# Local cross-attention on one core: totals of the weights on GpSimd, the last pair by tile, two residuals through TensorE

## The chip, the cores and the metric

The kernel runs on one core of one Trainium2 chip. The metric is device time in microseconds (us) from the launch to the last store; the tables give the median of the timed runs. The core has five engines with a program each, which meet only at semaphores: TensorE (PE; its weight loads are listed as PEld), VectorE (DVE), ScalarE (ACT), GpSimd (POOL), and SyncE (SP), which issues DMAs here.

## The reference, cut to what matters

```
q   = rmsnorm(x, gamma_q) @ Wq.T                    # x: 2048 tokens x 256
k,v = rmsnorm(ctx, gamma_kv) @ Wk.T, ... @ Wv.T     # ctx: 1601 rows x 256
mask   = |key position - index of the token| <= 1   # three neighbours; index < 64 here
scores = q . k / sqrt(16)                           # 16 heads of 16
w      = square(relu(scores)) where mask, else 0
out    = (w / max(sum of w, 1e-6)) @ v
y      = x + out @ Wo.T
```

## The kernel before, in words

The 2048 tokens are 16 tiles of 128 (tokens on the partitions), handled in eight **pairs** of tiles, 0 to 7 (LAST is 7). For each pair TensorE projects `q` (`project_q`, L928), picks the three key rows of each token by a matmul of a one-hot matrix with a table of keys (`pick_keys`, into `ps_k`, L906), and later the three value rows in the same way (`pick_values`, into `ps_v`). VectorE multiplies keys and queries (`multiply_keys`, tile `prod`, L626) and sums them by head (`sum_heads`, tile `score`, L642). ScalarE clips and squares the scores (`weigh`, tiles `positive` and `weight`). VectorE adds the weights of the three neighbours (`sum_weights`, tile `total`, L649). GpSimd bounds the totals from below by a term that stands for the RMS norm of the token (`add_eps` and `bound_total`, tiles `bound_eps` and `total_b`, L786 and L796), VectorE inverts them (`invert_total`, tile `inverse`, L656), GpSimd scales the weights (`normalise`, tile `weight_n`, L777), and VectorE multiplies the picked values with them (`weigh_pair`, tile `wv`, L666). GpSimd adds the three neighbours' products (`sum_two` and `sum_third`, L803 and L809), TensorE transposes the result (`turn`, into `ps_t`), ScalarE copies it (`copy_turned`, tile `o_t`), TensorE multiplies with the output weights (`project_out`, into `ps_qy`, L981), ScalarE copies that to `y_sb` (`copy_y`), GpSimd adds the input x (`add_x`, into `xs`, L813), and SyncE stores the pair.

The squares of x, on which the bound rests, come from ScalarE too (`squares`, sixteen instructions of L413). The two last pairs end tile by tile, in the order (6,0), (7,0), (6,1), (7,1): `weigh_late`, `sum_two_late`, `turn_late`, `project_out_late`, and VectorE adds x itself from PSUM (L736). Pairs 5 and 7 skip GpSimd's additions: TensorE adds their three products while it transposes them.

Nothing is scheduled by a tool. On each engine the order of the calls in the program is the order in which they run, and an instruction at the head of an engine that waits for a semaphore holds all that stand behind it. Before the pairs there is a stage that makes the tables: the keys' table from the first half of `wkv`, the values' table from the second half (`project_rows` with `v_table`, L879, waits for the load of that half, `in_v`; then `rows` on ScalarE and GpSimd, `shift_rows` on TensorE). TensorE runs some matmuls without use there (`stay_awake`). The one-hot matrix of pairs 4 to 7 is made by GpSimd in one instruction of 1024 columns (L771). All loads go through SyncE's queue, one behind the other, apart from two small ones.

## Time and profile before

| | us |
|---|---|
| median of three timed runs (66.54 to 67.25) | 67.22 |
| time of the profiled execution | 65.57 |
| its span, first to last instruction | 63.8 |
| VectorE busy | 49.4 (78%) |
| TensorE matmuls busy | 55.8 (88%) |
| GpSimd busy | 40.0 (63%) |
| ScalarE busy | 30.2 (47%) |

The profiled execution lies outside the timed runs, 1.65 us under their median. Times of steps are from its trace and count from the start of its span. Busy matmuls overlap, so TensorE's share says less than the share of the others.

### The profile page before, as it was taken

The numbers are of one execution on the slowest core, as the hardware profiler recorded it, in microseconds if no ns is written. First come the engines' busy times: TensorE is split into PE (matmuls) and PEld (weight loads), VectorE is DVE, ScalarE is ACT, GpSimd is POOL, SyncE is SP. The second block draws the span as 40 slices with busy tenths as digits, with TensorE's granted clock in tenths as the row PEclk, the third lists the DMA queues.
The fourth block names the chain that finished last, engine by engine and source line by source line (L and its number), as shares of the span: only waits on it lengthen the run. The fifth ranks groups of instructions, "written<-read, shape, count | busy, mean of one in ns | idle before, by whom it ended". The sixth has DMA issues, their size and how long they took to land. (4 is left out here: it accounts for less than half of the span.)

```text
span 63.8 us, 1005 instructions
## 1 busy us (share of the span) xinstructions
PE 55.8 (88%) x283; PEld 43.9 (69%) x283; DVE 49.4 (78%) x60; ACT 30.2 (47%) x89; POOL 40.0 (63%) x68
## 2 busy tenths in 40 slices
PE   3999898995999997959969999999999998999900
PEld 2654776872786885648848987878787977588700
DVE  4243709999639999999999999998999979933220
ACT  0937432186298783093087618863308181136100
POOL 5700507207956333039999999899999457999700
DMA  0497999999999500000000000310002600002794
GB/s 0 96 325 220 243 249 361 336 339 379 367 349 360 206 22 0 0 0 0 0 0 0 0 0 0 114 51 5 10 0 74 242 14 0 5 0 73 251 339 159
DMA packets 7254, 8.27 MB, mean 130 GB/s; under 512 B 704, under 2 KB 6096, under 8 KB 7248
## 3 DMA queue, kind: packets, MB, share of 16 engines
q1 hardware_dynamic: 6784, 7.90, 38.5%
q10 hardware_dynamic: 464, 0.31, 1.5%
q8 instruction: 2, 0.03, 0.2%
q14 instruction: 4, 0.03, 0.2%
HBM read 6.11 MB, written 2.10 MB: 129 GB/s over the span
## 5 line engine op out<-in xcount | busy, mean ns | idle before, releaser
L928 PE MATMUL ps_qy<-wq,xt 128*128 128x256 f32 x60 | 14.5, 383 | 0.9 <-ACT q L419 0.6
L642 DVE TENSOR_REDUCE score<-prod 128x96 f32<-128x1536 f32 x8 | 13.9, 1732 | 0.1
L928 PEld LDWEIGHTS ps_qy<-wq,xt 128*128 128x128 f32 x60 | 11.1, 189 | 3.1 <-issue 1.7
L666 DVE TENSOR_TENSOR wv<-ps_v,weight_n 128x1536 f32<-128x1536 f32 (+1 forms) x8 | 12.3, 1535 | 0.1
L626 DVE TENSOR_TENSOR prod<-ps_k,q 128x1536 f32<-128x1536 f32 x7 | 12.2, 1738 | 0.1
L981 PE MATMUL ps_qy<-wo,o_t 128*128 128x256 f32 x48 | 11.6, 384 | 0.3 <-ACT y_sb L429 0.3
L981 PEld LDWEIGHTS ps_qy<-wo,o_t 128*128 128x128 f32 x48 | 8.7, 190 | 2.2 <-ACT o_t L424 0.8
L906 PE MATMUL ps_k<-table,onehot 128*128 128x512 f32 (+1 forms) x34 | 8.8, 377 | 0.4 <-DVE prod L626 0.3
L813 POOL TENSOR_TENSOR xs<-xs,y_sb 128x512 f32<-128x512 f32 x6 | 7.5, 1275 | 0.1
L906 PE MATMUL ps_v<-table,onehot 128*128 128x512 f32 (+1 forms) x28 | 6.9, 368 | 0.7 <-DVE wv L666 0.7
L906 PEld LDWEIGHTS ps_k<-table,onehot 128*128 128x128 f32 x34 | 5.6, 189 | 1.8 <-issue 0.9
L419 ACT ACTIVATE q<-ps_qy 128x512 f32<-128x512 f32 x7 | 4.2, 594 | 5.8 <-PE ps_qy L928 5.8
L777 POOL TENSOR_TENSOR weight_n<-weight,inverse 128x96 f32<-128x96 f32 x8 | 3.1, 391 | 6.0 <-DVE inverse L656 6.0
L413 ACT ACTIVATE x_sq<-xs 128x256 f32<-128x256 f32 x16 | 6.6, 411 | 0.3
L796 POOL TENSOR_SCALAR total_b<-total,bound_eps 128x16 f32<-128x16 f32 x16 | 4.9, 319 | 2.9 <-DVE total L649 2.4
L809 POOL TENSOR_TENSOR wv<-wv 128x512 f32<-128x512 f32 x5 | 6.4, 1276 | 0.3
L803 POOL TENSOR_TENSOR wv<-wv 128x512 f32<-128x512 f32 x5 | 6.4, 1280 | 0.2 <-DVE wv L666 0.2
L964 PE MATMUL ps_t<-ident,wv 128*128 128x128 f32 x44 | 6.3, 277 | 0.0
L424 ACT ACTIVATE o_t<-ps_t 128x512 f32<-128x512 f32 x6 | 3.6, 593 | 5.7 <-PE ps_t L964 5.7
L964 PEld LDWEIGHTS ps_t<-ident,wv 128*128 128x128 f32 x44 | 5.0, 141 | 1.3 <-POOL wv L809 0.5
L429 ACT ACTIVATE y_sb<-ps_qy 128x512 f32<-128x512 f32 x6 | 3.6, 594 | 4.3 <-PE ps_qy L981 3.2
L906 PEld LDWEIGHTS ps_v<-table,onehot 128*128 128x128 f32 x28 | 4.4, 189 | 1.6 <-DVE wv L666 1.1
(80 smaller groups left out, 69.1 us busy)
## 6 DMA issues: line engine op xcount, KB each, us to landing
xs<-x SPq DMA_DIRECT2D x4, 512.0 KB, 10.8
xt<-x_t SPq DMA_DIRECT2D x3, 512.0 KB, 9.0
y<-xs SPq DMA_DIRECT2D x6, 256.0 KB, 2.1
wkv<-wkv_t SPq DMA_DIRECT2D x2, 256.0 KB, 6.6
xt<-x_t SPq DMA_DIRECT2D x2, 256.0 KB, 4.6
index_all<-index_row SPq DMA_DIRECT2D x1, 512.0 KB, 9.0
wq<-wq_t SPq DMA_DIRECT2D x1, 256.0 KB, 3.3
index_all<-index_row SPq DMA_DIRECT2D x1, 256.0 KB, 6.2
```

The source lines that it names most:

```text
L413: nc.scalar.activation(x_sq[:], xs[:, n], ACT.Square, scale=SQUARE_SCALE, accum_out=bound[:, n:n + 1]).then_inc(bound_ready, 1)
L626: nc.vector.tensor_tensor(prod[:].rearrange(by_pair, a=2, j=NEIGHBOURS), ps_k[:].rearrange(by_pair, a=2, j=NEIGHBOURS), q[:, p % Q_HELD].u ...
L642: nc.vector.tensor_reduce(score[:, p % 2], prod[:].rearrange("p (n d) -> p n d", d=HD), AX_X, ALU.add).then_inc(scored, 1)
L666: return nc.vector.tensor_tensor(wv[:, p % 2, at].rearrange("p (n d) -> p n d", d=HD), values_bank(p)[:, at].rearrange("p (n d) -> p n d", ...
L796: nc.gpsimd.tensor_scalar(total_b[:, at], total[:, at], bound_eps[:, 2 * p + a:2 * p + a + 1], None, ALU.max).then_inc(bounded, 1)
L803: nc.gpsimd.tensor_tensor(w[:, :, 0], w[:, :, 0], w[:, :, 1], ALU.add).then_inc(half_summed, 1)
L809: nc.gpsimd.tensor_tensor(w[:, :, 0], w[:, :, 0], w[:, :, 2], ALU.add).then_inc(summed, 1)
L813: nc.gpsimd.tensor_tensor(xs[:, 2 * p:2 * p + 2], xs[:, 2 * p:2 * p + 2], y_sb[:, p % 2], ALU.add).then_inc(finished, 1)
L906: last = nc.tensor.matmul(ps[:, at:end], onehots[:, a * P:(a + 1) * P], rows_of[:, kv, at - a * ND:end - a * ND], start=True, stop=True)
L928: last = nc.tensor.matmul(to, xt[:, c, at + a * P:at + (a + 1) * P], wq[:, c], start=c == 0, stop=c == C - 1)
L964: last = nc.tensor.matmul(to[:, c], w[:, a, j, c * P:(c + 1) * P], ident[:], start=j == 0, stop=j == count - 1, is_transpose=True)
L981: last = nc.tensor.matmul(to, o_t[:, p % 2, c, a * P:(a + 1) * P], wo[:, c], start=c == 0, stop=c == C - 1)
```

## The change

1. `sum_weights` of pairs 0 to 6 leaves VectorE (one reduction of 128x32 from 128x96) and becomes two additions of 128x32 on GpSimd.
2. The last pair is scored, weighed, totalled, bounded, inverted and normalised by tile (`sum_heads_last`, `weigh_last`, `sum_weights_last`, `bound_last`, `invert_last`, `normalise_last`); its totals stay on VectorE.
3. For pairs 0 and 1 `project_out` first multiplies x with the identity into the same PSUM tile; ScalarE then copies the sum straight into `xs`, from which it is stored. `add_x` of these pairs is gone from GpSimd.
4. For pair 5 VectorE adds x itself from PSUM (`finish_fifth`); `copy_y` and `add_x` of that pair are gone, and its store moves ahead of those of pairs 3 and 4.
5. The one-hot matrix of pairs 4 to 7 is made in two instructions of 512 columns, after the first totals; `add_eps` is called apart from `bound_total`, and the squares of all pairs come earlier on ScalarE.
6. The orders on the four engines are written anew; q has four buffers instead of three. On VectorE the first test of `beyond` stands before the norm, `value_load` behind it; the matmuls without use are cut differently (two of 256 columns, three of 64, later two of 128, where three of 256 stood), and the sum of the context's squares is taken with 64 columns instead of one. The fourth late transpose goes to another bank, and one wait before `project_out_late(1)` is gone.

```diff
+    ADDED_BY_TENSOR = 2
...
             def store(p):
-                sp.wait_ge(finished, p + 1)
+                if p < ADDED_BY_TENSOR:
+                    sp.wait_ge(y_copied, p + 1)
+                else:
+                    sp.wait_ge(finished, p - ADDED_BY_TENSOR + 1)
...
             def copy_y(p):
                 act.wait_ge(y_ready, p + 1)
-                wait_for(act, finished, p - 1)
-                nc.scalar.activation(y_sb[:, p % 2], ps_qy[:], ACT.Copy).then_inc(y_copied, 1)
+                if p < ADDED_BY_TENSOR:
+                    nc.scalar.activation(xs[:, 2 * p:2 * p + 2], ps_qy[:], ACT.Copy).then_inc(y_copied, 1)
+                else:
+                    wait_for(act, finished, p - ADDED_BY_TENSOR - 1)
+                    nc.scalar.activation(y_sb[:, p % 2], ps_qy[:], ACT.Copy).then_inc(y_copied, 1)
...
+            def sum_heads_last(a):
+
+                dve.wait_ge(multiplied, PAIRS)
+                dve.wait_ge(clipped, LAST - 1)
+                at = slice(a * NH // 2, (a + 1) * NH // 2)
+                nc.vector.tensor_reduce(score[:, LAST % 2, at], prod[:, a * ND:(a + 1) * ND].rearrange("p (n d) -> p n d", d=HD),
+                                        AX_X, ALU.add).then_inc(late_scored, 1)
...
+            def finish_fifth():
+
+                dve.wait_ge(y_ready, LAST - 1)
+                at = slice(2 * (LAST - 2), 2 * (LAST - 1))
+                nc.vector.tensor_tensor(xs[:, at], xs[:, at], ps_qy[:], ALU.add).then_inc(fifth_finished, 1)
...
             multiply_keys(1)
-            sum_weights(0)
             sum_heads(1)
...
+            def sum_weights(p):
+
+                pool.wait_ge(weighed, p + 1)
+                wait_for(pool, bounded, 2 * p)
+                w = weight[:, p % 2].rearrange("p (a j h) -> p a j h", a=2, j=NEIGHBOURS)
+                to = total[:].rearrange("p (a h) -> p a h", a=2)
+                nc.gpsimd.tensor_tensor(to, w[:, :, 0], w[:, :, 1], ALU.add).then_inc(half_totalled, 1)
+                pool.wait_ge(half_totalled, p + 1)
+                nc.gpsimd.tensor_tensor(to, to, w[:, :, 2], ALU.add).then_inc(totalled, 1)
...
             def project_out_tile(p, a, to):
+                add_x = p < ADDED_BY_TENSOR
+                if add_x:
+                    nc.tensor.matmul(to, ident[:], xs[:, 2 * p + a], start=True, stop=False)
                 for c in range(C):
                     last = nc.tensor.matmul(to, o_t[:, p % 2, c, a * P:(a + 1) * P], wo[:, c],
-                                            start=c == 0, stop=c == C - 1)
+                                            start=c == 0 and not add_x, stop=c == C - 1)
...
             project_out_late(0)
             turn_late(2)
-            pe.wait_ge(late_v_weighed, 4)
             project_out_late(1)
```

**GpSimd, from the one-hot matrix to the first scaled weights.** `bound_eps` is `add_eps`, `total` with 128x32 the new additions, `weight_n` is `normalise`, `rows` the rounding rest of the values' table. Before:

```order
L768 TENSOR_SCALAR onehot<-index_all,key 128x512 [waits in_index]
L771 TENSOR_SCALAR onehot<-index_all,key 128x1024 [waits in_index_rest]
L786 TENSOR_SCALAR bound_eps<-bound 128x2 [waits bound_ready]
L796 TENSOR_SCALAR total_b<-total,bound_eps 128x16 [waits eps_added,totalled]
L796 TENSOR_SCALAR total_b<-total,bound_eps 128x16
L777 TENSOR_TENSOR weight_n<-weight,inverse 128x96 [waits inverted]
L837 TENSOR_TENSOR rows<-wv,rows 66x256 [waits scaled_v_ready,v_rounded]
```

Now:

```order
L823 TENSOR_SCALAR onehot<-index_all,key 128x512 [waits in_index]
L842 TENSOR_SCALAR bound_eps<-bound 128x2 [waits bound_ready]
L851 TENSOR_TENSOR total<-weight 128x32 [waits weighed]
L853 TENSOR_TENSOR total<-total,weight 128x32 [waits half_totalled]
L862 TENSOR_SCALAR total_b<-total,bound_eps 128x16 [waits eps_added,totalled]
L862 TENSOR_SCALAR total_b<-total,bound_eps 128x16
L842 TENSOR_SCALAR bound_eps<-bound 128x2 [waits bound_ready]
L920 TENSOR_TENSOR rows<-wv,rows 66x256 [waits scaled_v_ready,v_rounded]
L851 TENSOR_TENSOR total<-weight 128x32 [waits bounded,weighed]
L853 TENSOR_TENSOR total<-total,weight 128x32 [waits half_totalled]
L833 TENSOR_TENSOR weight_n<-weight,inverse 128x96 [waits inverted]
```

The bounding of pair 0 no longer stands behind the 1024 columns, and the scaling of pair 0 now stands behind the values' rounding rest and the totals of pair 1.

**VectorE, from the last product to the late weighing.** Rows with `far_v` and the branches around them are not run with these indices. Before:

```order
L626 TENSOR_TENSOR prod<-ps_k,q 128x1536 [waits scored,q_copied,k_picked]
L649 TENSOR_REDUCE total<-weight 128x32 [waits bounded,weighed]
L642 TENSOR_REDUCE score<-prod 128x96 [waits clipped,multiplied]
L656 RECIPROCAL inverse<-total_b 128x32 [waits normalised,bounded]
L649 TENSOR_REDUCE total<-weight 128x32 [waits bounded,weighed]
L606 COMPARE_AND_BRANCH
L609 TENSOR_TENSOR ps_v<-ps_v,far_v 128x1536 [waits v_picked]
L606 UNCONDITIONAL_BRANCH [waits far_v_joined]
L666 TENSOR_TENSOR wv<-ps_v,weight_n 128x768 [waits turned,v_picked,normalised]
L656 RECIPROCAL inverse<-total_b 128x32 [waits normalised,bounded]
L666 TENSOR_TENSOR wv<-ps_v,weight_n 128x768 [waits turned,v_picked,normalised]
```

Now:

```order
L659 TENSOR_TENSOR prod<-ps_k,q 128x1536 [waits scored,q_copied,k_picked]
L705 RECIPROCAL inverse<-total_b 128x32 [waits normalised,bounded]
L683 TENSOR_REDUCE score<-prod 128x48 [waits clipped,multiplied]
L639 COMPARE_AND_BRANCH
L642 TENSOR_TENSOR ps_v<-ps_v,far_v 128x1536 [waits v_picked]
L639 UNCONDITIONAL_BRANCH [waits far_v_joined]
L718 TENSOR_TENSOR wv<-ps_v,weight_n 128x768 [waits turned,v_picked,normalised]
L691 TENSOR_REDUCE total<-weight 128x16 [waits bounded,late_weighed]
L683 TENSOR_REDUCE score<-prod 128x48 [waits clipped,multiplied]
L700 RECIPROCAL inverse<-total_b 128x16 [waits normalised,late_bounded]
L718 TENSOR_TENSOR wv<-ps_v,weight_n 128x768 [waits turned,v_picked,normalised]
L691 TENSOR_REDUCE total<-weight 128x16 [waits bounded,late_weighed]
```

The first late weighing moves up between the two halves of the last scoring; the second half of pair 7 (not shown) now follows `finish_fifth` and its own inversion.

**GpSimd, the end.** `wv` with 128x256 are `sum_two_late` and `sum_third_late`. Before:

```order
L777 TENSOR_TENSOR weight_n<-weight,inverse 128x96 [waits v_weighed,inverted]
L786 TENSOR_SCALAR bound_eps<-bound 128x2 [waits bound_ready]
L796 TENSOR_SCALAR total_b<-total,bound_eps 128x16 [waits inverted,eps_added,totalled]
L796 TENSOR_SCALAR total_b<-total,bound_eps 128x16
L825 TENSOR_TENSOR wv<-wv 128x256 [waits late_v_weighed]
L777 TENSOR_TENSOR weight_n<-weight,inverse 128x96 [waits v_weighed,inverted]
L831 TENSOR_TENSOR wv<-wv 128x256 [waits late_half_summed]
L825 TENSOR_TENSOR wv<-wv 128x256 [waits late_v_weighed]
L831 TENSOR_TENSOR wv<-wv 128x256 [waits late_half_summed]
L813 TENSOR_TENSOR xs<-xs,y_sb 128x512 [waits y_copied] x3
```

Now:

```order
L833 TENSOR_TENSOR weight_n<-weight,inverse 128x96 [waits v_weighed,inverted]
L879 TENSOR_TENSOR xs<-xs,y_sb 128x512 [waits y_copied]
L889 TENSOR_SCALAR total_b<-total,bound_eps 128x16 [waits inverted,eps_added,late_totalled]
L906 TENSOR_TENSOR wv<-wv 128x256 [waits late_v_weighed]
L897 TENSOR_TENSOR weight_n<-weight,inverse 128x48 [waits v_weighed,late_inverted]
L912 TENSOR_TENSOR wv<-wv 128x256 [waits late_half_summed]
L906 TENSOR_TENSOR wv<-wv 128x256 [waits late_v_weighed]
L912 TENSOR_TENSOR wv<-wv 128x256 [waits late_half_summed]
L889 TENSOR_SCALAR total_b<-total,bound_eps 128x16 [waits inverted,eps_added,late_totalled]
L897 TENSOR_TENSOR weight_n<-weight,inverse 128x48 [waits v_weighed,late_inverted]
L879 TENSOR_TENSOR xs<-xs,y_sb 128x512 [waits y_copied]
```

The bounding and scaling of the second half of pair 7 now stand behind all four late additions, and one `add_x` stands in the middle, one at the end.

## Rows read from the trace of the kernel before

**Rows 1.** Windows: engines' busy us (instructions) by stretch, TensorE's granted clock, DMA.

```profile
0.00:10.00 10.00, 8.66 (x45) 6.03 (x45) 4.15 (x14) 4.74 (x13) 2.90 (x13) 1.00 0.72 196
...
20.00:30.00 10.00, 8.76 (x41) 7.06 (x42) 10.00 (x12) 5.88 (x22) 3.74 (x11) 1.00 0.18 63
...
40.00:50.00 10.00, 9.90 (x57) 8.18 (x55) 9.82 (x10) 5.04 (x15) 9.41 (x14) 1.00 0.16 55
```

**Rows 2.** VectorE in order of time: start, us, what, [idle before, releaser].

```profile
15.24 1.75 DVE L642 TENSOR_REDUCE score<-prod 128x96 f32<-128x1536 f32 x1
18.55 0.35 DVE L656 RECIPROCAL inverse<-total_b 128x32 f32<-128x32 f32 x1 [1.56 <-POOL total_b L796]
18.87 1.76 DVE L626 TENSOR_TENSOR prod<-ps_k,q 128x1536 f32<-128x1536 f32 x1
20.54 0.25 DVE L649 TENSOR_REDUCE total<-weight 128x32 f32<-128x96 f32 x1
20.71 1.74 DVE L642 TENSOR_REDUCE score<-prod 128x96 f32<-128x1536 f32 x1
22.37 0.34 DVE L656 RECIPROCAL inverse<-total_b 128x32 f32<-128x32 f32 x1
22.63 1.71 DVE L626 TENSOR_TENSOR prod<-ps_k,q 128x1536 f32<-128x1536 f32 x1
...
44.10 0.35 DVE L656 RECIPROCAL inverse<-total_b 128x32 f32<-128x32 f32 x1 [0.18 <-POOL total_b L796]
...
47.64 1.75 DVE L626 TENSOR_TENSOR prod<-ps_k,q 128x1536 f32<-128x1536 f32 x1
```

**Rows 3.** GpSimd in order of time, around VectorE's first long wait.

```profile
14.73 2.84 POOL L771 TENSOR_SCALAR onehot<-index_all,key 128x1024 fp32r<-128x1024 int32 x1 [3.15 <-DMA index_all<-index_row]
17.55 0.19 POOL L786 TENSOR_SCALAR bound_eps<-bound 128x2 f32<-128x2 f32 x1
17.91 0.61 POOL L796 TENSOR_SCALAR total_b<-total,bound_eps 128x16 f32<-128x16 f32 x2 [0.17 <-POOL bound_eps L786]
```

**Rows 4.** TensorE in order of time, where the values' weights arrive.

```profile
16.10 1.08 PE L879 MATMUL ps_t<-wkv,cx_g 128*66 128x256 f32 x4 [0.90 <-DMA wkv<-wkv_t]
16.82 1.05 PE L906 MATMUL ps_k<-table,onehot 128*128 128x512 f32 x4
```

**Rows 5.** Groups by line and shape: count, busy us, mean ns, idle before.

```profile
L813 POOL TENSOR_TENSOR xs<-xs,y_sb 128x512 f32<-128x512 f32 x6 | 7.5, 1275 | 0.1
L777 POOL TENSOR_TENSOR weight_n<-weight,inverse 128x96 f32<-128x96 f32 x8 | 3.1, 391 | 6.0 <-DVE inverse L656 6.0
L786 POOL TENSOR_SCALAR bound_eps<-bound 128x2 f32<-128x2 f32 x8 | 1.5, 193 | 0.0
L666 DVE TENSOR_TENSOR wv<-ps_v,weight_n 128x768 f32<-128x768 f32 x2 | 1.9, 926 | 0.1
L736 DVE TENSOR_TENSOR xs<-xs,ps_k 128x256 f32<-128x256 f32 x3 | 1.3, 421 | 2.4 <-PE ps_k L981 2.4
```

**Rows 6.** TensorE in order of time: one output projection and the pick behind it.

```profile
36.08 1.89 PE L981 MATMUL ps_qy<-wo,o_t 128*128 128x256 f32 x8
37.61 1.04 PE L906 MATMUL ps_k<-table,onehot 128*128 128x512 f32 x4
```

**Rows 7.** VectorE, GpSimd and SyncE in order of time, at the end.

```profile
54.27 0.73 POOL L831 TENSOR_TENSOR wv<-wv 128x256 f32<-128x256 f32 x1
...
54.35 1.82 DVE L666 TENSOR_TENSOR wv<-ps_k,weight_n 128x768 f32<-128x768 f32 x2
...
60.76 0.42 DVE L736 TENSOR_TENSOR xs<-xs,ps_k 128x256 f32<-128x256 f32 x1 [0.44 <-PE ps_k L981]
...
61.23 0.51 SPq L333 DMA_DIRECT2D y<-xs  x1
```

**Rows 8.** TensorE in order of time: the first and the last late transposes.

```profile
55.05 0.44 PE L964 MATMUL ps_v<-ident,wv 128*128 128x128 f32 x2
...
58.02 0.82 PE L964 MATMUL ps_t<-ident,wv 128*128 128x128 f32 x6
```

More of the change, by code:

```diff
@@ L333, in store_late, with store_fifth @@
                 sp.dma_start(y_tiles[:, 2 * p + a], xs[:, 2 * p + a]).then_inc(stored, 16)
-            for p in range(LAST - 2):
+            def store_fifth():
+                at = slice(2 * (LAST - 2), 2 * (LAST - 1))
+                sp.wait_ge(fifth_finished, 1)
+                sp.dma_start(y_tiles[:, at], xs[:, at]).then_inc(stored, 16)
+            for p in range(LAST - 4):
+                store(p)
+            store_fifth()
+            for p in range(LAST - 4, LAST - 2):
                 store(p)
             store_late(2)
-            store(LAST - 2)
             store_late(3)
@@ L484, in copy_turned_late, with weigh_last @@
                 nc.scalar.activation(o_t[:, p % 2, :, a * P:(a + 1) * P], late_t[i], ACT.Copy).then_inc(late_turned_copied, 1)
+            def weigh_last(a):
+                at = slice(a * NH // 2, (a + 1) * NH // 2)
+                act.wait_ge(late_scored, a + 1)
+                act.wait_ge(weighed, LAST)
+                nc.scalar.activation(positive[:, at], score[:, LAST % 2, at], ACT.Relu).then_inc(late_clipped, 1)
+                act.wait_ge(late_clipped, a + 1)
+                act.wait_ge(normalised, LAST - 1)
+                nc.scalar.activation(weight[:, LAST % 2, at], positive[:, at], ACT.Square).then_inc(late_weighed, 1)
+            act.wait_ge(q_ready, 1)
+            nc.scalar.activation(q[:, 0, 1], second_q, ACT.Copy).then_inc(q_copied, 1)
+            copy_q(1)
+            squares(0)
+            weigh(0)
+            squares(1)
+            copy_q(2)
+            round_rows(1, rescale, v_table, 0)
+            nc.scalar.activation(scaled_v, centre[1], ACT.Copy, scale=rescale[:]).then_inc(scaled_v_ready, 1)
+            weigh(1)
+            copy_q(3)
+            squares(2)
+            fill_table(table, 1, v_table, 0, range(NEIGHBOURS))
+            squares(3)
+            copy_q(4)
+            weigh(2)
+            squares(4)
+            squares(5)
+            copy_q(5)
+            squares(6)
+            weigh(3)
+            squares(7)
+            copy_q(6)
+            copy_turned(0)
+            copy_q(7)
+            copy_turned(1)
+            weigh(4)
+            copy_y(0)
+            copy_turned(2)
+            weigh(5)
+            copy_y(1)
+            copy_turned(3)
+            copy_y(2)
+            weigh(6)
+            copy_y(3)
+            copy_turned(4)
+            copy_turned(5)
+            weigh_last(0)
+            copy_y(4)
+            weigh_last(1)
             copy_turned_late(0)
             copy_turned_late(1)
-            copy_y(5)
             copy_turned_late(2)
@@ L551, in _ @@
             fill_table(table, 0, k_table, 0)
-            dve.wait_ge(beyond_ready, 1)
-            is_beyond = dve.value_load(beyond[0:1, 0:1], min_val=0, max_val=1)
             dve.wait_ge(key_ready, 2)
@@ L661, in weigh_values @@
                     join_far_values(p)
-                dve.wait_ge(normalised, p + 1)
+                if p == LAST:
+                    dve.wait_ge(late_normalised, first + 1)
+                else:
+                    dve.wait_ge(normalised, p + 1)
                 dve.wait_ge(v_picked, p + 1)
@@ L858, in _ @@
             sum_third(4)
-            add_x(1)
+            sum_weights(6)
+            bound_total(6)
             add_x(2)
-            bound_pair(6)
             normalise(6)
-            bound_pair(7)
+            add_x(3)
+            bound_last(0)
             sum_two_late(0)
-            normalise(7)
+            normalise_last(0)
             sum_third_late(0)
@@ L868, in _ @@
             sum_third_late(1)
-            add_x(3)
+            bound_last(1)
+            normalise_last(1)
             add_x(4)
-            add_x(5)
         @block.tensor
@@ L897, in sum_context @@
                 for c in range(C):
-                    last = nc.tensor.matmul(key_sums, cx_sq[:, c], ones[:, 0:1], start=c == 0, stop=c == C - 1)
+                    last = nc.tensor.matmul(key_sums, cx_sq[:, c], ones[:, 0:HALF], start=c == 0, stop=c == C - 1)
                 last.then_inc(cx_summed, 1)
@@ L1013, in _ @@
             sum_context(0)
-            stay_awake(3)
+            pe.wait_ge(reach_part_ready, 1)
+            pe.wait_ge(ident_ready, 1)
+            nc.tensor.transpose(turned_reach, reach_part[:], ident[0:REACH, 0:REACH]).then_inc(reach_part_turned, 1)
+            stay_awake(2)
+            stay_awake(3, HALF)
             pe.wait_ge(in_k, 16)
```

219 lines of the change are left out of this document (113 added, 106 removed).

## The prediction

> **What bounds the kernel now.** I read the windows first, because the shares of the whole span mix stages. From 20 us to 50 us VectorE is busy without a gap (10.00 of 10 us, and 9.82 of 10) while the matmuls of TensorE leave some room and GpSimd fills up only later, from 3.74 to 9.41 us in ten [rows 1]. So in the middle an instruction taken from VectorE is worth its whole distance to the next one, provided the others keep up. Then I read VectorE in order of time for the places where it is not the bound. The first is pair 1: its score starts at 15.24 and ends at 16.99, and the inversion of pair 0 starts only at 18.55, after 1.56 us of idle time put down to GpSimd's bounding [rows 2]. GpSimd was late because the 1024 columns of the one-hot matrix (14.73 to 17.57) stood ahead of it [rows 3]. The second place is the end: the last two late weighings start at 54.35, the last late transpose at 58.02, and the last store is issued at 61.23 of 63.8 [rows 7, 8].
>
> **The front.** With the 1024 columns cut and moved back, pair 0's bounding needs only the squares, the weights and its additions. ScalarE takes the squares of pair 0 ahead of the weights, about 1 us, so I expect the weights near 14.9, the totals near 15.5 and the bounds near 16.3, all before the score of pair 1 ends at about 17.0. The inversion then waits for nothing, and 1.56 us would be gained. But something is late next. The product of pair 2 needs picked keys, and on TensorE that pick stands behind the projection of the values, which waited for its weights until 16.10; the pick starts at 16.82 and ends at 17.87 [rows 4]. The order of the loads does not change, so I keep 17.87 and start the product of pair 2 at 17.92 instead of 18.87 [rows 2]. **Gain 0.95 us**, not 1.56. The earlier test of `beyond`, the earlier transposition and the new warm-up matmuls all lie ahead of this load, in slack of 0.90 us at TensorE [rows 4]; I cost them at nothing, and if they took more than 0.9 us the rest would show.
>
> **The totals.** A total costs VectorE little: from the start of the one at 20.54 to the next instruction are 0.17 us [rows 2]. And not all of it is won. The product before it ends at 20.63, the score behind it starts at 20.71: it ran in the gap in which the score waits for its own product. Where the new order puts the score right behind its product (pairs 1 and 2), I expect nothing. For pairs 2 to 5, whose totals (called after the products of pairs 3 to 5) stood between other work or where another product now fills that gap, four times 0.17 makes 0.66 us. The wait of 0.18 at 44.10 [rows 2] goes as well, since GpSimd loses additions there.
>
> What GpSimd pays: an addition of 32 elements does not occur. The addition of 512 elements takes 1275 ns and the one of 96 takes 391 ns [rows 5], which gives 2.13 ns an element and, by the same line, about 255 ns for 32. The ends are 193 ns, the shortest instruction there, and 391 ns, the one three times its size [rows 5]; I take the line. Two with a gap of 0.1 make about 0.6 us a pair, 4.3 us for seven pairs. The three `add_x` that leave GpSimd save 3 x 1.275 = 3.8 us [rows 5]. In a steady pair GpSimd then has two additions of 512, one scaling, one bounding of 0.61 [rows 3] and 0.6 of totals, about 4.3 us, against three instructions of 1.66 and an inversion of 0.26, 5.2 us, on VectorE [rows 2]. It keeps up, with 0.9 us a pair to spare.
>
> The Trainium skill speaks against this move: the GPSIMD Engine Reference, sections 3.1 and 4.1, gives GpSimd about 2.6 cycles an element for two inputs and advises VectorE for elementwise work and for sums along the free dimension. At the 1.2 GHz it states that is 2.17 ns an element, which agrees with the 2.13 ns of this case; by its advice the totals would stay and 0.66 us would be forgone. The windows decide here: the engine that is faster for the work is the full one.
>
> **Order and waits of the middle.** I went through the new order pair by pair with the distances of the old trace (1.65 us for a large instruction of VectorE, 1.53 for a projection, 0.79 for a pick on TensorE). VectorE meets two new waits. The weighing of pair 0 now comes before the score of pair 3 and needs values picked at about 23.5: 0.18 us. The weighing of pair 5 needs GpSimd's scaling at about 44.5: 0.08 us. So from the product of pair 3, now near 21.7 instead of 22.63 [rows 2], to that of pair 7 the gain is 0.66 + 0.18 - 0.26 = **0.58 us**, and the product of pair 7 starts near 46.15 instead of 47.64 (0.95 + 0.58, less 0.04 of rounding).
>
> **The identity on TensorE.** One output projection keeps TensorE for 37.61 - 36.08 = 1.53 us in eight instructions [rows 6]; x through the identity adds half as many, 0.77 us, for each of pairs 0 and 1. They delay the pick of values of pair 4, which I expect at 40.3; VectorE wants it at 40.9. So 0.6 us of cover is left, and I cost the 1.54 us at nothing. Without that cover it costs up to 1.54. ScalarE copies 512 columns of PSUM as before, only to another place, also at nothing, and the stores of pairs 0 and 1 start earlier. The queue of SyncE takes pair 5's store ahead of pair 3's; no last store waits for either.
>
> **The end.** Splitting the last scoring by tile lets the first late weighing run at about 49. From there GpSimd sets the pace, in its written order: scaling of pair 6 until 48.7, `add_x` 1.25 to 49.9, bounding of the first tile to 50.5, late addition to 51.2, scaling to 51.6, three late additions of 0.73 [rows 7] to 53.8, bounding of the second tile to 54.1. Then VectorE inverts (54.45), GpSimd scales (54.8), and the last weighing runs to 55.8. `finish_fifth` has to fit before that inversion: 512 columns lie between 421 ns for 256 and 926 ns for 768 [rows 5], so about 0.68, from 53.05, when the last ordinary projection is done, to 53.75; 0.4 us of slack. TensorE is free for its last late transpose at about the same time, 55.8: its late work began at 55.05 and took 2.97 us up to the transpose at 58.02 [rows 8]; now it begins near 52.6 and waits some 0.3 for the third weighing. The transpose thus starts at 55.85 instead of 58.02, **2.17 us** earlier, of which 1.5 came from before and **0.7** from the end itself. What follows it is unchanged: 2.74 us to the last addition at 60.76, and the last store [rows 7].
>
> **Sum.** 0.95 + 0.58 + 0.7 = 2.2 us. Against the profiled execution that is a span of 61.6 instead of 63.8 and a time of 63.4 instead of 65.57. Its median stands 1.65 higher, and I take the same difference off it: 67.22 - 2.2 = **65.0 us**.
>
> **Rivals.** *GpSimd becomes the bound.* If an addition of 32 columns costs its upper end, 391 ns, each total takes 0.27 more. The last ordinary total, the scaling of pair 6 and all behind it then come about 0.4 later, and two or three of the earlier hand-overs 0.1 to 0.2: 0.8 us, which makes 65.8. For it: the end is a chain on GpSimd. Against: 0.9 us to spare a pair.
>
> *TensorE becomes the bound.* If its picks come later than I reckon, the identity's 1.54 us is not hidden: 66.5. For it: it is the busiest engine, 9.90 of 10 us from 40 to 50 [rows 1]. Against: such a share counts overlapping matmuls, and the 0.6 us of cover.
>
> *The clock of TensorE falls (slower).* The waking matmuls are thinned out to three of 64 columns where 256 stood. Should the granted clock, 1.00 in the first 10 us [rows 1], which is 2.4 GHz, fall to 1.2 GHz for half of them, some 4.3 of the 8.66 us of matmuls there [rows 1] would take twice as long; 0.9 of it is hidden before the values' weights, 3.4 are not: 65.0 + 3.4 = 68.4. It decides for slower from about 3.1 us of matmuls at half clock (2.2 + 0.9). Against: the stretch without work is not longer than before, the transposition having moved into it. The Trainium skill, TensorE: Matmul & The Clock Gate, Part 1, says that idleness lowers this clock and activity raises it; the trace shows no low level anywhere, so nothing here tells how near it is.
>
> *The front gains more.* If the values' weights land earlier, or the late chain loses the wait on `add_x`, 0.8 more: 64.2. *The change has no effect*, because the end is held by stores or by something the trace does not show: 67.2.
>
> **How the numbers follow.** Forecast 65.0: 0.50. GpSimd 65.8: 0.17. TensorE 66.5: 0.11. More gain 64.2: 0.12. Clock 68.4: 0.06. No effect 67.2: 0.04. The range from 63.9 to 66.8 takes in the first four with the 0.35 by which runs differ, and leaves out 0.1 by these cases and as much for what I overlook. About 1% is what a measurement of this kernel can tell from no change, so faster is below 66.55: the forecast, GpSimd, more gain and about a third of TensorE, 0.82; within 1% 0.11; slower 0.07.
>
> **What would show it.** Right: the idle time before the first inversion gone, VectorE's product of pair 2 at 17.9 behind TensorE's pick; the product of pair 7 near 46.2; additions of 32 columns near 255 ns; the last late transpose near 55.9 behind the last weighing. Wrong: an idle VectorE before weighings with GpSimd or TensorE as releaser, a granted clock under 1.00, or a pick of pair 2 that no longer hangs on the load.

## The result and the profile after

| | before | after |
|---|---|---|
| median, us | 66.55 (64.9 to 67.33, 10 runs) | 63.77 (63.35 to 64.84, 10 runs) |
| profiled execution: time, span, us | 65.57, 63.8 | 63.2, 61.4 |

The ratio of the times is 0.979, with a 95% interval from 0.973 to 0.985: faster by 2.1%. This ratio and those below compare only undisturbed runs of both kernels, while the medians take in all runs, and as the times of the kernel before fall into two groups, near 65 and near 67.2 us, its median lies further off than the ratio says.

The page of the changed kernel: the busy row, and the chain that ended last, by engine.

```profile
PE 55.9 (91%) x295; PEld 45.9 (75%) x295; DVE 49.0 (80%) x57; ACT 29.9 (49%) x90; POOL 39.8 (65%) x81
...
PE 91%; issue 1%; DVE 1%; ACT 1%; POOL 0%; POOLq 0%
```

Its windows, to be held against [rows 1]:

```profile
20.00:30.00 10.00, 9.88 (x51) 8.49 (x50) 9.97 (x9) 8.54 (x33) 9.75 (x21) 1.00 0.15 52
30.00:40.00 10.00, 10.00 (x56) 8.63 (x56) 10.00 (x9) 3.90 (x9) 8.81 (x14) 1.00 0.08 28
40.00:50.00 10.00, 9.93 (x58) 8.55 (x56) 9.93 (x12) 4.28 (x10) 8.29 (x15) 1.00 0.14 52
```

VectorE is as full as it was, but TensorE has become as full beside it: both are at about 10 of 10 us, and the chain back from the last instruction runs almost wholly (91%) through TensorE. GpSimd, which had 3.74 us of work from 20 to 30 us, has 9.75.

VectorE in order of time, which answers to [rows 2]:

```profile
15.24 1.75 DVE L675 TENSOR_REDUCE score<-prod 128x96 f32<-128x1536 f32 x1
16.91 0.34 DVE L705 RECIPROCAL inverse<-total_b 128x32 f32<-128x32 f32 x1
17.17 1.72 DVE L659 TENSOR_TENSOR prod<-ps_k,q 128x1536 f32<-128x1536 f32 x1
...
20.85 1.72 DVE L659 TENSOR_TENSOR prod<-ps_k,q 128x1536 f32<-128x1536 f32 x1
...
45.09 1.75 DVE L659 TENSOR_TENSOR prod<-ps_k,q 128x1536 f32<-128x1536 f32 x1
```

The inversion follows the score of pair 1 without the 1.56 us of waiting. Products: pair 2 at 17.17 instead of 18.87 (1.70 earlier), pair 3 at 20.85 (1.78), pair 7 at 45.09 (2.55). GpSimd and TensorE show why ([rows 3, 4]):

```profile
14.22 0.19 POOL L842 TENSOR_SCALAR bound_eps<-bound 128x2 f32<-128x2 f32 x1 [3.11 <-ACT wkv L434]
14.70 0.25 POOL L851 TENSOR_TENSOR total<-weight 128x32 f32<-128x32 f32 x1 [0.29 <-ACT weight L462]
...
15.38 0.61 POOL L862 TENSOR_SCALAR total_b<-total,bound_eps 128x16 f32<-128x16 f32 x2
...
15.14 1.08 PE L977 MATMUL ps_t<-wkv,cx_g 128*66 128x256 f32 x4
15.87 1.06 PE L1004 MATMUL ps_k<-table,onehot 128*128 128x512 f32 x4
```

The bounds are done at 15.99, 0.9 us before they are wanted. And the matmuls of the values' projection start at 15.14 without a wait; before they waited 0.90 for the load until 16.10. The load lands at about 15.1 here: only the instruction that loads the weights into TensorE waits 0.30 for it, while the matmuls ahead of it still run. The keys' pick of pair 2 is therefore done at 16.93, ahead of the inversion's end, and the load no longer holds the product back. The new operations by line and shape (count, busy us, mean ns, idle before), beside [rows 5]:

```profile
L851 POOL TENSOR_TENSOR total<-weight 128x32 f32<-128x32 f32 x7 | 1.8, 251 | 0.3 <-ACT weight L462 0.3
L1080 PE MATMUL ps_qy<-xs,ident 128*128 128x256 f32 x8 | 2.4, 379 | 0.0
```

The end, VectorE and then TensorE ([rows 7, 8]):

```profile
52.28 0.69 DVE L737 TENSOR_TENSOR xs<-xs,ps_qy 128x512 f32<-128x512 f32 x1 [0.43 <-PE ps_qy L1082]
...
53.60 0.96 DVE L718 TENSOR_TENSOR wv<-ps_k,weight_n 128x768 f32<-128x768 f32 x1 [0.41 <-POOL weight_n L897]
...
57.57 0.42 DVE L791 TENSOR_TENSOR xs<-xs,ps_k 128x256 f32<-128x256 f32 x1 [0.44 <-PE ps_k L1082]
...
54.12 1.03 PE L1082 MATMUL ps_k<-wo,o_t 128*128 128x256 f32 x4
54.99 0.82 PE L1062 MATMUL ps_v<-ident,wv 128*128 128x128 f32 x6
55.64 1.89 PE L1082 MATMUL ps_k<-wo,o_t 128*128 128x256 f32 x8
```

The last late transpose starts at 54.99 (58.02 before) directly behind TensorE's own work, and the last addition at 57.57 instead of 60.76: 3.19 us earlier. The span is only 2.4 shorter. The missing 0.8 lies behind the last addition, 3.83 us from its start to the end instead of 3.04. Windows of that stretch (the last three numbers are the granted clock, the DMA share and GB/s):

```profile
58.50:59.00 0.50, 0.00 (x0) 0.00 (x0) 0.00 (x0) 0.00 (x0) 0.00 (x0) 1.00 0.36 107
59.00:59.50 0.50, 0.00 (x0) 0.00 (x0) 0.00 (x0) 0.00 (x0) 0.00 (x0) 1.00 0.50 172
59.50:60.00 0.50, 0.00 (x0) 0.00 (x0) 0.00 (x0) 0.00 (x0) 0.00 (x0) 1.00 0.03 4
60.00:60.50 0.50, 0.00 (x0) 0.00 (x0) 0.00 (x0) 0.00 (x0) 0.00 (x0) 1.00 0.06 12
```

and the DMA queues from 58.5 to 59.0 (packets, MB, share of 16 engines):

```profile
q1 hardware_dynamic: 37, 0.04, 20.7%
q8 instruction: 1, 0.02, 15.2%
```

The packet of instructions counts for 15.2% of 16 engines over 0.5 us, which is 1.2 us of one engine. The stores are through by 59.5 but for a few packets that trickle, one at a time (a share of 0.06 is one engine of 16), until 60.5. Nothing else runs in that stretch, and SyncE's last wait is for the stores, so they are what the end of the span waits for.

### The profile page after: what moved, and what is told of

Its sections match the earlier page's. It is cut to its first block, busy times and chain, and to the rows that moved or that the text cites. A ratio compares the mean times of both kernels' runs of the same rounds, so it can differ in the third digit from the quotient of the medians.

```text
span 61.4 us, 1043 instructions
## 1 busy us (share of the span) xinstructions
PE 55.9 (91%) x295; PEld 45.9 (75%) x295; DVE 49.0 (80%) x57; ACT 29.9 (49%) x90; POOL 39.8 (65%) x81
## 4 chain that ended last, share of the span: by engine, by line
PE 91%; issue 1%; DVE 1%; ACT 1%; POOL 0%; POOLq 0%
PE ps_qy L1026 22%; PE ps_qy L1082 17%; PE ps_k L1004 10%; PE ps_v L1004 9%; PE ps_t L1062 7%; PE ps_v L1101 5%; PE ps_k L1082 4%; PE ps_v L988 3%; PE ps_qy L1080 3%; PE ps_v L1062 2%; PE ps_k L977 2%; PE ps_t L977 2%; PE ps_v L1082 2%; PE ps_t L1026 1%; PE ps_t L996 1%
## 5 line engine op out<-in xcount | busy, mean ns | idle before, releaser
L675 DVE TENSOR_REDUCE score<-prod 128x96 f32<-128x1536 f32 x7 | 12.2, 1740 | 0.2
L434 ACT ACTIVATE wkv<-xs 128x256 f32<-128x256 f32 x16 | 6.6, 413 | 0.3
L1062 PE MATMUL ps_t<-ident,wv 128*128 128x128 f32 x38 | 5.3, 273 | 0.1
L1062 PEld LDWEIGHTS ps_t<-ident,wv 128*128 128x128 f32 x38 | 4.5, 141 | 0.8 <-issue 0.4
L862 POOL TENSOR_SCALAR total_b<-total,bound_eps 128x16 f32<-128x16 f32 x14 | 4.2, 318 | 0.5
L1101 PE MATMUL ps_v<-ones 128*128 128x256 bf16 (+2 forms) x18 | 3.4, 349 | 1.0 <-POOL ones L796 1.0
L879 POOL TENSOR_TENSOR xs<-xs,y_sb 128x512 f32<-128x512 f32 x3 | 3.8, 1275 | 0.0
L842 POOL TENSOR_SCALAR bound_eps<-bound 128x2 f32<-128x2 f32 x8 | 1.5, 188 | 3.1 <-ACT wkv L434 3.1
```

The lines of the kernel that those rows point to most:

```text
L434: nc.scalar.activation(x_sq, xs[:, n], ACT.Square, scale=SQUARE_SCALE, accum_out=bound[:, n:n + 1]).then_inc(bound_ready, 1)
L675: nc.vector.tensor_reduce(score[:, p % 2], prod[:].rearrange("p (n d) -> p n d", d=HD), AX_X, ALU.add).then_inc(scored, 1)
L862: nc.gpsimd.tensor_scalar(total_b[:, at], total[:, at], bound_eps[:, 2 * p + a:2 * p + a + 1], None, ALU.max).then_inc(bounded, 1)
L1062: last = nc.tensor.matmul(to[:, c], w[:, a, j, c * P:(c + 1) * P], ident[:], start=j == 0, stop=j == count - 1, is_transpose=True)
L1101: nc.tensor.matmul(ps_v[:, 0:columns], ones_half[:, 0:P], ones_half[:, 0:columns], start=True, stop=True)
```

## The experiments

Executions start with different offsets, so I compare distances on VectorE: from the product of pair 1 to that of pair 2, on to pair 3, on to pair 7, from there to the last addition, and from its start to the end of the span. From pair 3 to pair 7 is called the middle here, from pair 7 to the last addition the end. All are worked out from the starts of these instructions in each profiled execution, in us.

| kernel | 1 to 2 | 2 to 3 | 3 to 7 | 7 to last addition | to the end | median time |
|---|---|---|---|---|---|---|
| before | 5.47 | 3.76 | 25.01 | 13.12 | 3.04 | 66.55 |
| b1_before_again | 4.84 | 3.77 | 25.02 | 13.12 | 2.99 | 65.22 (one run) |
| b2_before_again | 4.15 | 3.77 | 25.01 | 13.13 | 2.98 | 64.83 (one run) |
| e4_only_split | 4.98 | 3.76 | 25.13 | 13.13 | 2.99 | 66.91 |
| e8_split_load_first | 3.76 | 3.71 | 25.13 | 13.11 | 3.05 | 64.49 |
| after | 3.72 | 3.68 | 24.24 | 12.48 | 3.83 | 63.77 |
| e0_after_again | 3.72 | 3.68 | 24.16 | 12.49 | 4.00 | 64.05 |
| e7_load_first | 3.72 | 3.68 | 24.14 | 12.49 | 3.98 | 62.77 |
| e5_last_whole | 3.72 | 3.68 | 24.27 | 12.68 | 2.52 | 63.13 |
| e9_whole_load_first | 3.72 | 3.68 | 24.14 | 12.67 | 2.58 | 62.63 |
| e6_one_identity | 3.72 | 3.68 | 24.60 | 12.32 | 2.54 | 63.39 |
| e1_no_identity | 3.72 | 3.68 | 24.14 | 12.31 | 2.53 | 62.50 |
| e2_totals_on_vector | 4.72 | 3.76 | 25.72 | 12.36 | 2.82 | 64.84 |
| e3_onehot_whole | 5.78 | 3.72 | 25.83 | 12.49 | 3.92 | 65.20 |

The kernel before ran beside the first four experiments with a median of 65.79 (29 runs), beside e5, e6, e0 and b1 with 65.67 (11 runs), beside the rest with 65.54 (17 runs). The middle columns repeat within 0.1 us, so they can tell parts apart that the times cannot. The first column does not repeat, since it hangs on loads, and each row is one execution.

**Without the identity** (x is left out of pairs 0 and 1).

```diff
-                add_x = p < ADDED_BY_TENSOR
+                add_x = False
```

> The changed kernel without the four matmuls of x with the identity; x is left out of the residual of pairs 0 and 1, all else stays. TensorE has 1.5 us less to do. Theory A (VectorE sets the pace of the middle, the identity is hidden): the time stays within 0.3 us of the changed kernel, and the last weighing of pair 7 starts where it did (53.6 us in the trace). Theory B (TensorE has become the bound, its chain is 91% of the span): 1.2 to 1.5 us less. In between, 0.3 to 0.5 us less, if both engines are full and the late transposes merely begin earlier (51.2 instead of 52.1) and then wait for the last weighing.

62.50 us (61.57 to 62.95), ratio 0.9495 (0.943 to 0.956). The middle is not shorter: 24.14 against 24.14 to 24.24. The end is, by 0.18 (12.31 against 12.49). The identity costs 0.2 us, not 1.54; most of the lower time is the last column, below. TensorE's 91% of the chain thus does not mean that TensorE sets the pace of the middle: theory B, 1.2 to 1.5 us, does not hold for the traced columns.

**One identity.** Pair 1 gets its x from GpSimd again.

```diff
-    ADDED_BY_TENSOR = 2
+    ADDED_BY_TENSOR = 1
...
             bound_total(5)
+            add_x(1)
             sum_two(4)
```

> The changed kernel with x through the identity for pair 0 alone; pair 1 goes back to the copy on ScalarE and the addition on GpSimd, in the gap of about 1 us that GpSimd has near 41 us. TensorE has 0.77 us less, GpSimd 1.28 us more. Theory A (both are hidden): within 0.3 us of the changed kernel. Theory B (TensorE's order is the bound): 0.5 to 0.8 us less. Rival (GpSimd is full): 0.3 us or more above the changed kernel, with VectorE waiting for the scaling of pair 5.

63.39 us (62.54 to 63.84), ratio 0.9665 (0.958 to 0.975). GpSimd's additional 1.27 us costs 0.4 in the middle (24.60), and the end gains 0.17: 0.2 to 0.3 us worse than with two in the sum of both columns (36.92 against 36.63 to 36.72). Its time is not longer than that of the changed kernel, because its last column is 2.54.

**Totals back on VectorE**, called at seven places of its new order.

```diff
+                nc.vector.tensor_reduce(total[:].rearrange("p (a h) -> p a h", a=2),
+                                        weight[:, p % 2].rearrange("p (a j h) -> p a h j", a=2, j=NEIGHBOURS), AX_X,
+                                        ALU.add).then_inc(totalled, 1)
...
-                nc.gpsimd.tensor_tensor(to, w[:, :, 0], w[:, :, 1], ALU.add).then_inc(half_totalled, 1)
-                pool.wait_ge(half_totalled, p + 1)
-                nc.gpsimd.tensor_tensor(to, to, w[:, :, 2], ALU.add).then_inc(totalled, 1)
```

> The changed kernel with the totals of pairs 0 to 6 back on VectorE, one reduction each, placed where their weights are ready, and without the two additions on GpSimd. Theory A: VectorE gets 7 x 0.17 us, of which those behind the products of pairs 1 and 2 fall into a gap: 0.7 to 0.9 us more than the changed kernel. Theory B (TensorE is the bound): within 0.3 us of the changed kernel, since VectorE's extra work would be absorbed. Theory C (the additions on GpSimd cost more than they save): 0.3 us or more less.

64.84 us (63.96 to 65.96), ratio 0.9934 (0.989 to 0.998). From pair 3 to pair 7 takes 25.72: 1.5 us more than in the changed kernel and 0.7 more than before. VectorE in its trace:

```profile
24.07 1.76 DVE L726 TENSOR_TENSOR wv<-ps_v,weight_n 128x1536 f32<-128x1536 f32 x1 [0.15 <-PE ps_v L1002]
25.74 0.25 DVE L682 TENSOR_REDUCE total<-weight 128x32 f32<-128x96 f32 x1
25.91 1.74 DVE L675 TENSOR_REDUCE score<-prod 128x96 f32<-128x1536 f32 x1
...
42.08 0.25 DVE L682 TENSOR_REDUCE total<-weight 128x32 f32<-128x96 f32 x1
42.51 1.76 DVE L726 TENSOR_TENSOR wv<-ps_v,weight_n 128x1536 f32<-128x1536 f32 x1 [0.17 <-issue]
```

Each total there moves the next instruction by 0.17, or by more (0.43 at 42.08). With the totals on VectorE, middle and end together take 38.08, as before (38.13). The move is thus what the middle's gain rests on, and the other parts of the new order gain nothing there without it, with the totals at these seven places; other places were not tried. The front is 1.0 longer too (4.72): the first total, called ahead of the score of pair 1, holds VectorE 0.58 us for its weights, and the pick waited for the load, which adds 0.20. The whole time grew by less, as the last column is 1.0 shorter (below). One of the two waits that I had forecast shows in this run, the 0.15 at 24.07; with the totals on GpSimd it does not.

**The one-hot matrix in one instruction again**, ahead of the first totals.

```diff
+            pool.wait_ge(in_index_rest, 16)
+            spot_keys(EARLY, T)
             add_eps(0)
...
-            spot_keys(EARLY, MIDDLE)
...
-            spot_keys(MIDDLE, T)
```

> The changed kernel with the 1024 columns of the one-hot matrix in one instruction again, ahead of the first bounding on GpSimd. Theory A: the wait before the first inversion is back (1 to 1.5 us idle on VectorE near 17 us) and the time is 1.0 to 1.7 us more than the changed kernel. Rival (the front is slack, the gain came from the end): within 0.3 us of the changed kernel.

65.20 us (64.24 to 67.13), ratio 0.9954 (0.990 to 1.001): the gain is gone. In the profiled execution (67.04, span 65.2) the inversion waits 1.92 us for GpSimd and the product of pair 2 starts 5.78 us after that of pair 1. This execution also shows TensorE's clock falling. TensorE in order of time, and then windows:

```profile
19.79 0.62 PE L987 MATMUL ps_v<-rows,shift 66*128 66x256 f32 x3 [0.65 <-POOL rows L922]
21.14 0.94 PE L1003 MATMUL ps_k<-table,onehot 128*128 128x512 f32 x4 [0.74 <-DVE prod L659]
21.92 3.44 PE L1025 MATMUL ps_qy<-wq,xt 128*128 128x256 f32 x8
```

```profile
22.00:24.00 2.00, 2.00 (x7) 1.59 (x6) 2.00 (x3) 0.10 (x2) 0.55 (x2) 0.52 0.08 24
24.00:26.00 2.00, 2.00 (x8) 1.53 (x6) 0.68 (x1) 0.61 (x2) 0.00 (x0) 0.62 0.00 0
26.00:28.00 2.00, 2.00 (x10) 1.69 (x10) 1.70 (x2) 1.85 (x8) 1.26 (x5) 1.00 0.00 0
```

Behind two idle stretches of 0.65 and 0.74 us the granted clock is 0.52 and 0.62, near the 1.2 GHz level, and eight matmuls of a projection take 3.44 us instead of the usual 1.89. So its time in this execution is more than the stall; the stall by itself is the first column, 5.78 against 3.72. That the idle stretches brought the clock down is not shown: the kernel before idles 0.74 us ahead of 27.89 and stays at 1.00.

**The split alone.** The kernel before, with only its one-hot matrix cut.

```diff
-            pool.wait_ge(in_index_rest, 16)
-            nc.gpsimd.tensor_scalar(onehot[:, EARLY:T], index_all[:, EARLY:T], key[:, 0:1], None,
-                                    ALU.is_equal).then_inc(onehot_rest_ready, 1)
...
+            pool.wait_ge(in_index_rest, 16)
+            spot_keys(EARLY, 6 * PAIR)
...
+            spot_keys(6 * PAIR, T)
```

> The kernel before with nothing but the one-hot matrix of pairs 4 to 7 in two instructions of 512 columns behind the first two boundings. Theory A: the wait of 1.56 us before the first inversion goes, the pick of pair 2 behind the load of the values' weights takes part of its place: 0.9 to 1.6 us less than before. Rival (all parts are needed together, because TensorE holds the order of the old kernel): within 0.4 us of before.

66.91 us (63.96 to 67.59), ratio 0.990 (0.983 to 0.997), which is some 0.65 us less and lies between the theory and its rival. VectorE and TensorE:

```profile
17.41 0.34 DVE L656 RECIPROCAL inverse<-total_b 128x32 f32<-128x32 f32 x1
18.89 1.76 DVE L626 TENSOR_TENSOR prod<-ps_k,q 128x1536 f32<-128x1536 f32 x1 [1.14 <-PE ps_k L910]
...
17.08 1.08 PE L883 MATMUL ps_t<-wkv,cx_g 128*66 128x256 f32 x4 [1.37 <-DMA wkv<-wkv_t]
17.80 1.05 PE L910 MATMUL ps_k<-table,onehot 128*128 128x512 f32 x4
```

The stall before the inversion is gone, and 1.14 us of waiting for the keys' pick stand in its place, since the values' weights landed at 17.08. This is the limit that the prediction named as next; it is real, but it depends on the execution.

**The same with the values' weights loaded first.**

```diff
+            sp.dma_start(wkv[:, :, D:2 * D], wkv_t_tiles[:, :, D:2 * D]).then_inc(in_v, 16)
             sp.dma_start(index_all[:, EARLY:T], index_row[:, EARLY:T].broadcast_to([P, T - EARLY])).then_inc(in_index_rest, 16)
-            sp.dma_start(wkv[:, :, D:2 * D], wkv_t_tiles[:, :, D:2 * D]).then_inc(in_v, 16)
```

> The kernel before with the one-hot matrix of pairs 4 to 7 made in two instructions behind the first two boundings, and with the values' weights loaded ahead of the rest of the index rows. Theory A (in the run with the split alone the load took the place of the stall): now the inversion of pair 0 and the product of pair 2 both run without a long wait, the product of pair 2 starts at 17.0 to 17.5 instead of 18.9, and the time is 1.0 to 1.5 us below the run with the split alone, near 64.3 as the median in place of 66.9. Rival B (the load does not matter): the product stays near 18.0 to 18.9 and the time is within 0.5 us of 66.9 or of the lower group of that run's times, about 65.5.

64.49 us (63.87 to 67.41), ratio 0.991 (0.985 to 0.996). VectorE and TensorE:

```profile
16.84 0.34 DVE L656 RECIPROCAL inverse<-total_b 128x32 f32<-128x32 f32 x1
17.10 1.71 DVE L626 TENSOR_TENSOR prod<-ps_k,q 128x1536 f32<-128x1536 f32 x1
...
14.97 1.03 PE L883 MATMUL ps_t<-wkv,cx_g 128*66 128x256 f32 x4
```

Both waits are gone, and from pair 1 to pair 2 takes 3.76 us: 1.22 less than with the split alone, as theory A had it. The ratios of the two kernels overlap, though, so the times do not show it, and each figure is one execution. What the traces do show is the landing (issue plus time to landing): 13.0 to 13.9 in the three with this load first (e7, e8, e9), 14.6 to 17.1 in the eleven with the old order.

**The changed kernel with that load first** (the same two lines).

> The changed kernel with two loads exchanged on SyncE's queue: the second half of wkv (values' weights, 256 KB) ahead of the rest of the index rows (512 KB). Theory A (the front's gain hangs on this load): the values' projection starts at 14.3 to 15.2 us and no longer varies up to 16, the product of pair 2 starts at 17.0 to 17.4 us, and the time is 63.0 to 63.7 us, 0 to 0.8 below the changed kernel's 63.8 and 64.05. Rival B (the load's place is of no account; what is late next is the keys' pick for another reason, or the 1024 columns that now wait for the index rows): the product of pair 2 stays at 17.2 to 18.1, one-hot of pairs 4 and 5 starts 0.7 us later and the time is 63.8 or up to 0.7 more.

62.77 us (61.85 to 63.65), ratio 0.9605 (0.951 to 0.970). The traced columns equal those of the changed kernel, whose load happened to land in time in both its traces; the projection starts at 15.03 against 15.14 and 15.98. The traced execution took 63.18 us, as that of the changed kernel did (63.2). So where the lower median (theory A had 63.0 to 63.7) comes from stays open: no execution of the changed kernel with a late load was traced, none of the shorter ones of this kernel (61.85 to 62.5), and the changed kernel did not run beside it.

**The last pair whole.** `sum_heads_last`, `sum_weights_last`, `bound_last`, `invert_last` and `normalise_last` give way to the whole ones.

```diff
-            bound_last(0)
+            bound_total(7)
             sum_two_late(0)
-            normalise_last(0)
+            normalise(7)
             sum_third_late(0)
             sum_two_late(1)
             sum_third_late(1)
-            bound_last(1)
-            normalise_last(1)
             add_x(4)
```

> The changed kernel with the last pair scored, weighed, bounded, inverted and scaled as a whole again; its totals are one reduction on VectorE. Theory A (the split starts the late work earlier, worth the 0.5 to 0.7 us that the end gained): 0.4 to 0.9 us more than the changed kernel. Rival (the end is TensorE's 5.5 us of late matmuls, which begin only when the last ordinary projection ends; the split only moves waits): within 0.3 us of the changed kernel, and the last weighing of pair 7 even earlier, since its second scaling no longer stands behind four additions on GpSimd.

63.13 us (62.38 to 64.57), ratio 0.9635 (0.955 to 0.972). The end is 0.19 longer (12.68); that is all the split of the last pair is worth, neither the 0.4 to 0.9 of theory A nor a gain. The time is lower all the same, for the last column is 1.3 to 1.5 shorter.

**Both together**: last pair whole, load first.

> The changed kernel with the last pair scored and bounded whole and with the values' weights loaded ahead of the rest of the index rows: a candidate for the best version. Theory A (both are small gains and add up): 62.4 to 63.1 us, product of pair 2 at 17.0 to 17.4, last addition 12.7 us after the product of pair 7. Rival B (neither does anything): 63.1 to 64.0.

62.63 us (62.12 to 63.45), ratio 0.9648 (0.956 to 0.9735). With e7 it is the fastest complete kernel; the two cannot be told apart. Its windows behind the last addition (58.02):

```profile
59.00:59.50 0.50, 0.00 (x0) 0.00 (x0) 0.00 (x0) 0.00 (x0) 0.00 (x0) 1.00 0.31 113
59.50:60.00 0.50, 0.00 (x0) 0.00 (x0) 0.00 (x0) 0.00 (x0) 0.00 (x0) 1.00 0.43 150
60.00:60.50 0.50, 0.00 (x0) 0.00 (x0) 0.00 (x0) 0.00 (x0) 0.00 (x0) 0.87 0.00 0
```

No packet is left over, and no packet of instructions runs in this stretch. The page counts them:

```profile
q8 instruction: 2, 0.03, 0.3%
```

It counts three in the traces of the changed kernel (twice), of e7, e3 and e2, and two in all others. In the first four the third runs between 58.4 and 62.7, behind the start of the last addition, and 3.8 to 4.0 us pass from that start to the end (e3: 61.28 to 65.2). In e2 it runs between 58.1 and 58.6, with the last addition at 60.28, and 2.82 pass; single packets trickle there too, at 60.1 to 60.6, but most of the last stores' packets move after them. Without it 2.5 us pass in the kernels with the new order of stores. So 1.3 to 1.45 us of the changed kernel's end go with this fetch.

**Both kernels once more.**

> The changed kernel once more, on the chip of the runs beside it. All theories: the ratio to before of its first measurement, 0.979 (0.973 to 0.985), and the times of its runs in one group, where those of the kernel before fall into two (64.5 to 65.8 and 66.6 to 67.3 us).

64.05 us (62.32 to 64.68); five times lie from 63.53 up and one 1.2 below them, so they are not the one group that was expected, and no ratio is on record. The columns repeat; the values' projection starts at 15.98, but all of the front lies 0.9 later in this execution.

> The kernel before, one look. If the execution is one of the long ones (67 us, span 65.4), its trace tells where the 2.3 us between the two groups lie: at the front (a load that lands later, theory A), at the end (a last store that lands later, theory B), or in TensorE's clock (theory C, granted clock under 0.98).

65.22 us. The stall is 0.94 instead of 1.56 (the 1024 columns start 0.36 earlier and the product of pair 1 0.26 later), and the projection starts at 15.29.

> The kernel before once more, for a second trace of it. Theory A (the varying load explains part of its spread): where the values' projection starts after 16.5 us, the product of pair 2 is later than 18.9 and the time above 66; where it starts before 16, the one-hot matrix on GpSimd sets the product at 18.5 to 18.9 and the time is 65.0 to 65.8. Rival B: a long execution shows the same front as a short one, and is longer in the middle or behind the last store.

64.83 us. The stall is 0.25 (the 1024 columns started at 13.97, 0.76 earlier than in [rows 3], as their load landed earlier, and the product of pair 1 started 0.56 later), and the product of pair 2 starts at 18.11. In both executions the projection starts before 16 us and the time is near 65, as theory A has it, though the product comes 0.4 ahead of its 18.5 in this one; no longer execution was traced, so the other half of the theory stays open.

## Why the prediction held, and where its terms were off

The forecast of 65.0 us (63.9 to 66.8) has the sign right, and the two main gains, the stall that goes and the full VectorE that is relieved. The median of 63.77 lies just below the range, and the ratio of 0.979 is nearer to no change than the forecast's 0.967. The span of the profiled execution was forecast at 61.6 and is 61.4. That near match is luck: the front gained 0.75 us more than forecast, and 0.8 was lost behind the last addition, where nothing had been charged.

*Front: 0.95 forecast, 1.70 in this pair of traces.* The stall went as described. What I had as next, the load of the values' weights at 16.10, was not there; the projection started at 15.14, and the product of pair 2 at 17.17 instead of 17.9. Of the prediction's own signs of being wrong, the pick that no longer hangs on the load came true. The mistake was to take one landing as fixed. In the eleven traces of kernels with the loads in their old order that load lands anywhere from 14.6 to 17.1, and the stall of the kernel before itself is 1.56, 0.94 or 0.25. Over its three traces the way from pair 1 to pair 2 takes 4.82 on average against 3.72, a gain of 1.10; the 0.95 is nearer to that mean than to this pair of traces. The rival "the front gains more" is what the profiled execution shows.

*Totals and middle: 0.58 forecast, 0.77 to 0.87 found,* plus 0.08 between pairs 2 and 3. The addition of 32 columns takes 250 ns (255 forecast) and the wait of 0.18 at pair 6 is gone. The two new waits of 0.18 and 0.08 that I charged did not come. What the move is worth I had too small: put back into the new order, the totals cost 1.5 us, not 0.66 + 0.18, because in that order they stand between other instructions at every pair, and two of the five in the middle move the next instruction by 0.3 to 0.4 instead of 0.17. By the Trainium skill (GPSIMD Engine Reference, section 4.1) they belonged on VectorE; this case's numbers say otherwise where VectorE is full.

*Identity: 0 forecast, about 0.2 found.* It is hidden in the middle, although TensorE is at 10.00 of 10 us there; 0.18 shows at the end, where TensorE became what ends last. The rival of 66.5, with 1.54 us unhidden, fell.

*End: 0.7 forecast, 0.64 found* (13.12 less 12.48). The reason was half right. The chain through GpSimd came as described: its second bounding ends 7.82 us after the product of pair 7 starts (7.95 in my sum), the last weighing 9.47 after it (9.65). But the last transpose waited for TensorE's own work and started at 9.90, against the 9.70 of my sum. I had called the two equal; TensorE was the later, which the 0.18 of e1 fits. So the last transpose did not come "behind the last weighing", as the prediction had it. The split of the last pair is worth 0.19 of the 0.64; which part of the new order gives the rest was not tried singly.

*Behind the last addition: 0 forecast, 0.8 lost.* "What follows is unchanged" was wrong. The new end gives 0.45 (3.0 to 2.55 in the kernels without the third packet of instructions; I take the new order of stores for its cause, untried, though it fits that the DMA engines are full from 60.3 to 62.8 in the kernel before and about half busy behind the last addition of e9), and the third packet takes 1.3 to 1.45. I had counted engines and queues, not the program's own length: 1043 instructions instead of 1005. That this fetch is the cause rests on the five of fourteen traces that have it, and on the trickling packets behind it in the four where it runs last; no run moved it alone.

*From the span to the median.* I added the 1.65 us by which the median then stood above the profiled execution. That difference belongs to the spread of the kernel before; the changed kernel spread less in this measurement (63.35 to 64.84), though not in e0 (62.32 to 64.68). So its median is 1.2 lower than forecast while its span is 0.2 off. The rivals of a bound GpSimd and a falling clock fell with the additions of 250 ns and a granted clock of 1.00; e3 shows that the clock can fall in this kernel, there after TensorE had idled at 19 to 21 us.

## What to carry to other kernels

Work taken from a full engine counts by what stands next to it in the new order, so put it back alone in that order to price it. A load's landing is a distribution: where two arrivals race (here the load and the one-hot matrix), take several traces before one of them is called the limit, and move the small load that is waited for ahead of the large one that is not. Look at what runs behind the last instruction, too: 1.3 us went there with something that no line of the kernel names.

## What was not expected of the hardware

A packet of instructions of 0.02 MB, counted as 1.2 us of one DMA engine, went with a late end of the stores beside it: the two last stores of 128 KB landed after 2.3 to 2.4 us in the median, where they took 1.7 in the kernels with the same order of stores and without that packet. The packets that trickle fill one engine; that it is the same one fits, but is not shown. The Trainium skill, Runtime: NRT & Kernel Launch, section Instruction fetch mechanics, says that code is streamed in blocks of 16 KiB by the sequencer's own DMA queue, and that the cost is mostly hidden; the packet's size agrees. Here the end of the span came later with it, where nothing followed the stores that could cover it. Which engine's code it was, and why kernels of 1036 instructions have the third packet (e2) or not (e6), the traces do not say.

The same program's loads land up to 1.5 us apart from one execution to the next: the values' weights, issued at 6.2 us, landed 9.9, 8.8 and 8.4 us later in the three traces of the kernel before. Over the eleven traces with that order of loads they landed from 14.6 to 17.1 us, and the matmuls of the values' projection waited for them in three (until 16.10, 16.62 and 17.08).

In e3, after two idle stretches of 0.65 and 0.74 us, TensorE ran for some 4 us at a granted clock of 0.52 to 0.62, with a projection at 1.8 times its usual length (3.44 against 1.89 us). Before and behind this stretch the granted clock is 1.00, which is 2.4 GHz.
